# First V pair ahead of the first row maximum, unit 1's Q and K as a pair in slots 0 to 3, and ones written by GpSimd, in an adaLN transformer block on one Trainium2 core

## The chip, the core and the metric

The program runs on one core of one Trainium2 chip. The metric is device time in microseconds (us) of one execution. The engines are TensorE (PE in the profile; PEld is its weight load), VectorE (DVE), ScalarE (ACT), GpSimd (POOL) and SyncE (SP). SP computes nothing here: it issues DMAs in program order, and GpSimd issues some too. Every engine runs its own instruction list in order and meets the others only through semaphores.

## The reference, cut to what matters

Four batches of 512 tokens with 512 channels go through an attention part and a feed-forward part, both with adaptive layer norm. The change concerns only the start of the attention part.

```
mod = (silu(c) @ wmod).reshape(4, 6, 1, 512); sa, ca, ga, sb, cb, gb = its six parts
h = layernorm(x) * (1 + ca) + sa
q, k, v = (h @ W.T + b) for Wq, Wk, Wv, as 32 heads of 16 channels
att = softmax(mask(q k^T / 4)), causal;   x = x + ga' * ((att v) @ Wo.T + bo)
h = layernorm(x) * (1 + cb) + sb;         x = x + gb' * ffn(h)      (base product, low-rank experts, router)
```

## The kernel before, in words

**Units, slots, heads.** The 32 heads of a batch are cut into four units of 8 heads, so the attention phase has 16 units (batch by unit). A unit takes 12 slots. While slot k of unit o runs, two things are worked on side by side: the scores of unit o (L415), their exponentials on ScalarE (L625) and the mask on GpSimd, and the row maxima of unit o + 1 (product at L397, masked maximum on VectorE at L675). Three slots make one index j of 0 to 3, which stands for two heads, one in each half of the partitions; so slots 0 to 2 need the rows of j = 0, slots 3 to 5 those of j = 1, and so on. Unit -1 is the ramp: its 12 slots do row maxima of unit 0 only. Scores may start once the maxima of the first six slots have been turned (L438), copied to MT (L616) and sent by SP into rows of QS (L884, `sp_max_rows`, issued at slot 7); PE waits for them at slot 0 of unit 0.

**Precision in two parts.** Weights and activations are kept as a high and a low fp32r part, and a product is three partial products. Weights arrive raw; ScalarE writes the high part (`act_part`, L1476) and VectorE the low part (`dve_part`, L1515). `SLICES` says in which order the five slices of the weights are loaded and split, and `s_wlo` counts the low parts done. Unit 0 needs only the first 128 columns of Wq and Wk.

**Projections.** Q, K and V go through the two PSUM banks PJ. A "fill" is one bank's content, numbered from 0. A *single* (`pe_single`) is 12 full-height matmuls into one bank. A *pair* (`pe_pair_step`) fills both banks by 24 steps of two half-height matmuls (64 rows each, two at a time in the array); `spread` deals the steps out over slots, and a pair begins only when both banks have been emptied (`s_pjf`). A V fill is emptied by ScalarE alone (L594), a Q or K fill by ScalarE (high part into QE or KE, L589) and then VectorE (low part, L711), which counts `s_pjf`. In the slot functions of the ramp ScalarE and VectorE handle a Q or K fill ahead of that slot's maxima.

**The shuffle.** QE and KE are single buffers. Their rows are brought into head order in QS and KS by DMA: for unit 0 in 48 small DMAs (L854), one for each of Q and K, each j, each of three row blocks and each half of the partitions, half of them issued by SP and half by GpSimd (`first_shuffles`); for every later unit in 12 large DMAs (L877, `sp_heads`), by SP alone except for unit 1, where GpSimd issues 4 of them. QE and KE of unit 1 may be written only when all first rows of unit 0 have landed (`wait_first_rows` in `act_q`).

**The ramp before.** PE does the singles Q and K of unit 0 (fills 0, 1), then in slot 0 the singles Q and K of unit 1 (fills 2, 3), then the maxima of slot 0. Slots 1 and 2 hold V pair (0, 1) (fills 4, 5), slots 4 and 5 V pair (2, 3), slots 8 to 11 the pair Q and K of unit 2. GpSimd fills one half of AO with ones, and SP, behind its 24 shuffle DMAs, copies them into the rows of KS that meet the maximum rows (L1599).

Of the kernel before, what the change touches and what calls it, by code (L numbers as in the profile page):

```python
# [16 lines left out]
F32 = mybir.dt.float32  # L17
# [10 lines left out]
FT = KT  # L28
# [8 lines left out]
SHIFT_ROWS = 3 * HD  # L37
# [48 lines left out]
def pair_groups(o, last):  # L86


    if o < -1:
        return []  # L90
    if o < 0:
        return [((("v", (0, 0)), ("v", (0, 1))), 2, spread([(1, 0), (2, 0)])),
                ((("v", (0, 2)), ("v", (0, 3))), 4, spread([(4, 0), (5, 0)])),
                ((("q", 2), ("k", 2)), 6, spread([(8, 0), (9, 0), (10, 0), (11, 0)]))]
    u = o % FT
    if last and u:
        return []
    groups = []
    for n, (vh, tt, slots) in enumerate(V_PAIRS[u]):
        groups.append(((("v", (vh, tt)), ("v", (vh, tt + 1))), 2 * n, spread([(k, h) for k in slots for h in range(2)])))  # L100
    f = (u + 3) % FT
    slots = (8, 10, 11, 12, 14) if u > 1 else (10, 11, 12, 14)
    groups.append(((("q", f), ("k", f)), 4 if u < 2 else 2, spread([(k, h) for k in slots for h in range(2)])))
    return groups


def pair_number(kinds, o):

    kind, arg = kinds[0]
    if o < 0:  # L110
        return 2 if kind == "q" else arg[1] // 2
    before = (0, 3, 4, 6)[o % FT] + 8 * (o // FT) + 3
    return before + (len(V_PAIRS[o % FT]) if kind == "q" else (arg[1] // 2 if o % FT == 0 else 0))
# [19 lines left out]
def singles_at(o, k, last):  # L133

    if o == -1 and k == 0:
        return [("q", 1, 0), ("k", 1, 1)]
    if o % FT == 1 and not last and o >= 0:
        return [("x", kt, offset) for kt, offset in X_SLOTS.get(k, ())]
    if last and o >= 2:
        return {5: [("m", 2 * o - 2, 0)], 6: [("m", 2 * o - 1, 1)]}.get(k, [])  # L140
    return []
# [65 lines left out]
def adaln_block_kernel(nc, x, WqT, WkT, WvT, bqkv_cols, WoT, bo, WbT, b_base, loraAT, loraBT, bias_prior, active,  # L207
# [9 lines left out]
    with ctx:  # L217
# [91 lines left out]
        s_k = [sem(f"s_k{n}") for n in range(FT)]  # L309
        s_qg, s_kg = [sem(f"s_qg{n}") for n in range(2)], [sem(f"s_kg{n}") for n in range(2)]  # L310
        s_mrow = [sem(f"s_mrow{n}") for n in range(2)]
        s_ao = [sem(f"s_ao{n}") for n in range(2)]
        s_id, s_one, s_init = sem("s_id"), sem("s_one"), sem("s_init")
        s_ones = sem("s_ones")
# [87 lines left out]
        def pe_score_part(pe, b, o, k, h, part):  # L402

            f, j, s = o % 4, k // 3, k % 3
            if part == 0:
                if 4 * b + o == 0 and k == 0:
                    pe.wait_ge(s_ones, 32)
                if k % 6 == 0:
                    pe.wait_ge(s_mrow[k // 6], at(b, 128, 32 * (o + 1)))
                pe.wait_ge(s_ex[h], at(b, 48, 12 * o + k))  # L410
                if h == 1 and k in (2, 8):
                    pe.wait_ge(s_mtd, min(8 * b + 2 * o + (2 if k == 2 else 3), 2 * NU))
            i, off = SCORE_PARTS[s][part]
            n = L - 128 * i
            mm = nc.tensor.matmul(ST[h][:, off:off + n], KS[rows(h, 50), f, j, i * 128:(i + 1) * 128],  # L415
                                  QS[rows(h, 50), f, j, 128 * i:L], start=True, stop=True)
            if part == len(SCORE_PARTS[s]) - 1:
                mm.then_inc(s_st_[h], 1)
# [87 lines left out]
        def pe_singles(pe, b, o, k, last):  # L506
            for kind, arg, offset in singles_at(o, k, last):
                if kind == "x":
                    pe.wait_ge(s_xh, at(b, 4, 4 * (o // 4) + 8))
                if o == -1:  # L510
                    pe.wait_ge(s_wlo, {"q": 3, "k": 4}[kind])
                pe_single(pe, b, kind, arg, fill_base(o, last) + offset)

        def pe_pair_step(pe, b, kinds, oo, fill, n):


            if n == 0:
                for par in range(2):
                    pe.wait_ge(s_pjf[par], at(b, 10, fill // 2))
                if oo == -1:  # L520
                    pe.wait_ge(s_wlo, 5 if kinds[0][0] == "v" else 4)
            if n == PAIR_STEPS // 2:
# [282 lines left out]
        def pool_slot(pool, b, o, k, last=False):  # L805
# [5 lines left out]
            for kind, arg, fill, oo in ended(o, k, last):  # L811
                pool_aux(pool, b, kind, arg, fill, oo)
                if kind in "qk" and oo < 0 and arg < 2:
                    sp_heads(pool, b, kind, unit_of(oo, arg), fill, "gpsimd")
            if final and k in FINAL and k < 10:
# [17 lines left out]
        def wait_rows(eng, b, o, kinds="qk"):  # L833

            f, bb = o % 4, o // 4
            for kind in kinds:
                eng.wait_ge((s_q if kind == "q" else s_k)[f], 96 * (b + bb + 1) - (96, 32, 0, 0)[f])
                if f == 1 and b + bb == 0:
                    eng.wait_ge((s_qg if kind == "q" else s_kg)[f], 32)

# [5 lines left out]

        def first_heads(eng, kind, g, h):


            E, S, parts = (QE, QS, (0, 1, 0)) if kind == "q" else (KE, KS, (0, 0, 1))  # L850
            lo, hi = FIRST_HEADS[g]
            for j in range(lo, hi):
                for r, part in enumerate(parts):
                    eng.dma_start(S[64 * h + 16 * r:64 * h + 16 * r + 16, 0, j, :].bitcast(F32),  # L854
                                  E[64 * h + j:64 * h + 64:4, part, :].bitcast(F32)).then_inc(s_first[kind][g][h], 16)

        def first_shuffles(eng, h):

            for fill, kind in enumerate("qk"):
                eng.wait_ge(s_pjf[fill], 1)  # L860
                first_heads(eng, kind, 0, h)
            for g in range(1, len(FIRST_HEADS)):
                for kind in "qk":
                    first_heads(eng, kind, g, h)

        def sp_heads(sp, b, kind, o, fill, share="all"):

            E, S, s_rows, parts = (QE, QS, s_q, (0, 1, 0)) if kind == "q" else (KE, KS, s_k, (0, 0, 1))
            f = o % 4
            if share == "gpsimd":  # L870
                s_rows = s_qg if kind == "q" else s_kg
            sp.wait_ge(s_pjf[fill % 2], at(b, 10, fill // 2 + 1))
            for r, part in enumerate(parts):
                for h in range(2):
                    if share != "all" and (share == "gpsimd") != (h == 1 and r < 2):
                        continue
                    sp.dma_start(S[64 * h + 16 * r:64 * h + 16 * r + 16, f, :, :].rearrange("p j t -> p (j t)")  # L877
# [23 lines left out]
        def sp_slot(sp, b, o, k, last=False):  # L901
# [7 lines left out]
            for kind, arg, fill, oo in early + (ended(o, k, last) if 4 * b + o or k else []):  # L909
                if kind in "qk":  # L910
                    sp_heads(sp, b, kind, unit_of(oo, arg), fill, "sync" if oo < 0 and arg < 2 else "all")
            if k == 11 and not first:
# [55 lines left out]

        SLICES = [(WQ, 0, 128), (WK, 0, 128), (WQ, 128, D), (WK, 128, D), (WV, 0, D)]
        raw_of = {id(W): r for W, r in zip((WQ, WK, WV), raw_w)}  # L970
# [458 lines left out]
        def _(pe):  # L1429
# [27 lines left out]
            for fill, (kind, kt) in enumerate([("q", 0), ("k", 0)]):  # L1457
                pe.wait_ge(s_wlo, fill + 1)
                pe_single(pe, 0, kind, 0, fill)
            pe.wait_ge(s_init, 1)  # L1460
            phase_a(pe, pe_slot)
# [8 lines left out]
        def _(act):  # L1470
# [11 lines left out]
            for kt in range(KT):  # L1482
                act.wait_ge(s_x0, kt + 1)
                act.wait_ge(s_hl, max(kt - 1, 0))
                nc.scalar.activation(HF[:, kt % 2, :], XB[kt][:, :], ACT.Identity, scale=mod_col(1, kt, 0, 0),
                                     bias=mod_col(0, kt, 0, 0)).then_inc(s_hf0, 1)
            for fill, kind in enumerate("qk"):
                act_part(fill + 2)
                act_q(act, 0, kind, 0, fill)
            act_part(4)  # L1490
            phase_a(act, act_slot)
# [6 lines left out]
        def _(dve):  # L1498
# [30 lines left out]
            for kt in range(KT):  # L1529
# [5 lines left out]
                if kt == 1:  # L1535
                    dve_part(1)
            for fill, kind in enumerate("qk"):
                dve_part(fill + 2)
                dve_aux(dve, 0, kind, 0, fill, -2)
            dve_part(4)  # L1540
# [15 lines left out]
        def _(pool):  # L1556
            nc.gpsimd.memset(neg_half[:, :], -0.5)
            nc.gpsimd.memset(AO[:, 0, :, :], 1.0).then_inc(s_one, 1)
            nc.gpsimd.memset(ident[:, :], 0.0).then_inc(s_id, 1)
            pool.wait_ge(s_id, 1)  # L1560
            nc.gpsimd.affine_select(out=ident[:, :], in_=ident[:, :], compare_op=ALU.not_equal, fill=1.0, base=0,
                                    pattern=[[-1, 128]], channel_multiplier=1).then_inc(s_id, 1)
            pool_rstd(pool, 0, 0)
            nc.gpsimd.memset(tri[:, :], 0.0).then_inc(s_id, 1)
# [12 lines left out]
        def _(sp):  # L1577
# [18 lines left out]
            first_shuffles(sp, 0)  # L1596
            sp.wait_ge(s_one, 1)
            for h in range(2):
                sp.dma_start(KS[64 * h + SHIFT_ROWS:64 * h + SHIFT_ROWS + 2, :, :, :].rearrange("p f j t -> p (f j) t")  # L1599
                             .bitcast(F32), AO[0:2, 0, :, :].rearrange("p q c -> p (q c)").unsqueeze(1).to_broadcast([2, 4 * FT, L]))\  # L1600
                    .then_inc(s_ones, 16)
            phase_a(sp, sp_slot)
# [49 lines left out]
```

## Time and profile before

| | us |
|---|---|
| median of 3 runs | 577.27 |
| lowest, highest | 577.11, 578.33 |
| the profiled execution | 574.94 |
| its span on the core | 573.2 |
| mean granted clock of TensorE | 0.961 of full |

The span runs from the first to the last instruction; the execution's own time has 1.74 us around it. All terms are worked out inside the span.

### The profile page before, as it was taken

How to read it: one execution, taken by the hardware profiler on the slowest of the kernel's cores; microseconds unless marked ns; L12 is line 12 of the kernel's file. 1: busy time of each engine (PE TensorE's matmuls, PEld its weight loads, DVE VectorE, ACT ScalarE, POOL GpSimd, SP SyncE). 2: the span in 40 equal slices, each digit the busy share in tenths (PEclk: the TensorE clock that was granted, in tenths of full speed). 3: DMA queues.
4: the chain of work that ended last, by engine and by line, in shares of the span. 5: the costliest groups of instructions: out<-in, count | busy, mean ns of one | idle time of the engine just before them, and what ended most of it. 6: DMA issues, size and time to landing. Idle time of an engine off the chain costs nothing. (4 is left out here: it accounts for less than half of the span.)

```text
span 573.2 us, 12728 instructions
## 1 busy us (share of the span) xinstructions
PE 520.3 (91%) x4532; PEld 364.0 (63%) x4532; DVE 454.0 (79%) x1495; ACT 303.2 (53%) x607; POOL 181.7 (32%) x359
## 2 busy tenths in 40 slices
PE   3818899999999999999999999989989988999996
PEld 1517676566766567667666676644535777878884
DVE  4827879998988988998988888786754798778754
ACT  1601457666666866765767666665866033314040
POOL 2260123522322623232262323223644461333200
PEclk9968899999999999999999999986979998999999
DMA  8636262863954759549285484568945442404012
GB/s 286 247 111 102 36 80 45 162 90 58 117 73 61 100 125 114 73 62 114 52 104 75 61 116 81 72 92 259 292 159 169 107 137 37 141 8 150 16 73 75
DMA packets 48281, 62.09 MB, mean 108 GB/s; under 512 B 8824, under 2 KB 24504, under 8 KB 48218
## 3 DMA queue, kind: packets, MB, share of 16 engines
q1 hardware_dynamic: 47258, 59.96, 52.2%
q0 software_dynamic: 960, 1.31, 0.9%
q8 instruction: 37, 0.61, 0.5%
q14 instruction: 26, 0.21, 0.2%
HBM read 26.91 MB, written 8.66 MB: 62 GB/s over the span
## 5 line engine op out<-in xcount | busy, mean ns | idle before, releaser
L675 DVE CUSTOM_DVE_ANT_0 bank<-bank,tri 128x512 f32<-128x512 f32 (+3 forms) x512 | 241.1, 512 | 38.7 <-PE bank L397 34.6
L625 ACT ACTIVATE PR<-bank 128x512 f32<-128x512 f32 (+1 forms) x384 | 192.0, 528 | 75.7 <-PE bank L415 72.4
L789 POOL TENSOR_SCALAR_AFFINE_SELECT PR<-PR 128x256 f32<-128x256 f32 x256 | 97.8, 417 | 267.6 <-ACT PR L625 267.6
L397 PE MATMUL bank<-KS,QS 48*128 48x512 f32 (+3 forms) x512 | 142.5, 339 | 6.4 <-DVE MB L675 5.6
L415 PE MATMUL bank<-QS,KS 50*128 50x512 f32 (+3 forms) x512 | 138.1, 355 | 5.9 <-ACT PR L625 4.0
L476 PE MATMUL bank<-HT,WQ 64*128 64x512 f32 (+1 forms) x360 | 105.0, 400 | 2.8 <-DVE HT L1533 2.7
L397 PEld LDWEIGHTS bank<-KS,QS 48*128 48x128 f32 x512 | 87.6, 190 | 27.4 <-DVE MB L675 10.0
L476 PE MATMUL bank<-HT,WK 64*128 64x512 f32 (+1 forms) x360 | 104.3, 399 | 0.0
L415 PEld LDWEIGHTS bank<-QS,KS 50*128 50x128 f32 x512 | 82.1, 190 | 20.9 <-ACT PR L625 13.9
L455 PE MATMUL bank<-PR,V 128*17 128x512 f32 (+3 forms) x1024 | 86.2, 457 | 0.0
L480 PE MATMUL bank<-WV,HT 64*128 64x256 f32 x768 | 64.5, 298 | 15.3 <-issue 11.2
L675 DVE DVE_READ_ACCUMULATOR2_ANT MB<- 128x1 f32 x512 | 72.0, 141 | 0.0
L480 PEld LDWEIGHTS bank<-WV,HT 64*128 64x128 f32 x768 | 56.6, 197 | 20.5 <-issue 14.6
L476 PEld LDWEIGHTS bank<-HT,WQ 64*128 64x128 f32 (+1 forms) x360 | 59.7, 186 | 13.6 <-PE bank L476 3.5
L476 PEld LDWEIGHTS bank<-HT,WK 64*128 64x128 f32 (+1 forms) x360 | 60.0, 186 | 2.5
L455 PEld LDWEIGHTS bank<-PR,V 128*17 128x17 f32 x1024 | 24.4, 99 | 52.3 <-issue 48.5
L1049 PE MATMUL bank<-WB,H 128*128 128x512 f32 x192 | 48.4, 402 | 0.0
L1049 PE MATMUL bank<-WO,AT 128*128 128x512 f32 x192 | 46.5, 395 | 0.0
L1049 PEld LDWEIGHTS bank<-WB,H 128*128 128x128 f32 x192 | 36.1, 193 | 7.4
L1049 PEld LDWEIGHTS bank<-WO,AT 128*128 128x128 f32 x192 | 35.4, 188 | 7.7 <-issue 0.4
L631 ACT ACTIVATE OE<-bank 128x512 f32<-128x512 f32 x32 | 19.1, 597 | 27.6 <-PE bank L466 19.1
L1360 POOL TENSOR_TENSOR X<-X,GBO 128x512 f32<-128x512 f32 x16 | 22.3, 1403 | 15.6 <-DMA X<-in_x 15.3
(132 smaller groups left out, 543.5 us busy)
## 6 DMA issues: line engine op xcount, KB each, us to landing
QS<-QE SPq DMA_DIRECT2D x88, 128.0 KB, 4.7
KS<-KE SPq DMA_DIRECT2D x88, 128.0 KB, 6.6
ao_dram<-AO SPq DMA_DIRECT2D x16, 256.0 KB, 3.6
wm_late<-in_wmod SPq DMA_DIRECT2D x8, 512.0 KB, 7.1
AON<-ao_dram SPq DMA_DIRECT2D x4, 1024.0 KB, 9.2
X<-in_x SPq DMA_DIRECT2D x16, 256.0 KB, 7.2
out<-T SPq DMA_DIRECT2D x16, 256.0 KB, 2.0
XH<-in_x SPq DMA_DIRECT2D x3, 1024.0 KB, 8.5
```

Of the source, the lines that this page charges most:

```text
L397: mm = nc.tensor.matmul(MX[ring_bank[entry]][:, off:off + n], QS[rows(h, 48), f, j, qb * 128:(qb + 1) * 128], KS[rows(h, 48), f, j, 0:n], ...
L415: mm = nc.tensor.matmul(ST[h][:, off:off + n], KS[rows(h, 50), f, j, i * 128:(i + 1) * 128], QS[rows(h, 50), f, j, 128 * i:L], start=True, ...
L455: mm = nc.tensor.matmul(PO[32 * h4:32 * h4 + VW, 128 * i:L], V[:, i, head, :], PR[:, gi, h4, BLK_OFF[i]:BLK_OFF[i] + L - 128 * i], start=( ...
L476: return nc.tensor.matmul(dst[:, :], W[wi][tile, kt, arg * 128:(arg + 1) * 128], HT[hi][tile, kt, :], start=start, stop=stop)
L480: return nc.tensor.matmul(dst[:, 0:256], HT[hi][tile, kt, tt * 128:(tt + 1) * 128], WV[wi][tile, kt, vh * 256:(vh + 1) * 256], start=start ...
L625: nc.scalar.activation(PR[:, gi, 2 * h + jj, FILL_OFF[s]:FILL_OFF[s] + n], ST[h][:, 0:n], ACT.Exp, scale=HD ** -0.5).then_inc(s_ex[h], 1)
L631: nc.scalar.activation(OE[:, :], PO[:, :], ACT.Copy).then_inc(s_oe, 1)
L675: last = nc.vector.tensor_tensor_reduce(out=bank_[:, off:off + n], in0=bank_[:, off:off + n], in1=tri[:, L - n:L], scale=1.0, scalar=NEG, ...
L789: last = nc.gpsimd.affine_select(out=part, in_=part, compare_op=ALU.is_ge, fill=0.0, base=0, pattern=[[0, 2], [1, 128]], channel_multiplie ...
L1049: mm = nc.tensor.matmul(dst[:, :], act_parts[hi][:, kt, tt * 128:(tt + 1) * 128], w_parts[wi][:, kt, :], start=(kt == 0 and n == 0), stop= ...
L1360: nc.gpsimd.tensor_tensor(X1[:, n % 2, tt, :], X1[:, n % 2, tt, :], GBO[:, :], ALU.add).then_inc(s_xb, 1)
```

## The change

PE does V pair (0, 1) right behind the singles of unit 0, ahead of the first row maximum, as fills 2 and 3. Q and K of unit 1 are no longer singles but a pair (fills 4, 5) dealt over slots 0 to 3 of the ramp, and V pair (2, 3) takes slots 4 to 6. Wv is loaded and split third instead of fifth. The first shuffles of Q and K begin when the high part is written, and only those of the low part wait for VectorE; they are issued by one j at a time. Unit 1's 12 shuffle DMAs are all issued by SP. KS is filled with ones by four memsets on GpSimd at the very start, ahead of `pool_rstd`, and the ones' copy by SP, the memset of AO and the wait of the scores for them go.

```diff
@@ pair_groups, the ramp (o < 0) @@
-        return [((("v", (0, 0)), ("v", (0, 1))), 2, spread([(1, 0), (2, 0)])),
-                ((("v", (0, 2)), ("v", (0, 3))), 4, spread([(4, 0), (5, 0)])),
+        return [((("q", 1), ("k", 1)), 2, spread([(0, 0), (1, 0), (2, 0), (3, 0)])),
+                ((("v", (0, 2)), ("v", (0, 3))), 4, spread([(4, 0), (5, 0), (6, 0)])),
                 ((("q", 2), ("k", 2)), 6, spread([(8, 0), (9, 0), (10, 0), (11, 0)]))]
...
@@ singles_at @@
-    if o == -1 and k == 0:
-        return [("q", 1, 0), ("k", 1, 1)]
...
@@ pe_pair_step @@
                 if oo == -1:
-                    pe.wait_ge(s_wlo, 5 if kinds[0][0] == "v" else 4)
+                    pe.wait_ge(s_wlo, 3 if kinds[0][0] == "v" else 5)
...
@@ pool_slot @@
-                if kind in "qk" and oo < 0 and arg < 2:
-                    sp_heads(pool, b, kind, unit_of(oo, arg), fill, "gpsimd")
...
@@ first_shuffles @@
+            eng.wait_ge(s_ones, FT)
             for fill, kind in enumerate("qk"):
+                eng.wait_ge((s_qhi, s_khi)[fill], 1)
+                first_head(eng, kind, 0, h, (0,))
                 eng.wait_ge(s_pjf[fill], 1)
-                first_heads(eng, kind, 0, h)
-            for g in range(1, len(FIRST_HEADS)):
+                first_head(eng, kind, 0, h, (1,))
+                first_head(eng, kind, 1, h)
+            for j in (2, 3):
                 for kind in "qk":
-                    first_heads(eng, kind, g, h)
+                    first_head(eng, kind, j, h)
...
@@ order of the weights, and TensorE @@
-        SLICES = [(WQ, 0, 128), (WK, 0, 128), (WQ, 128, D), (WK, 128, D), (WV, 0, D)]
+        SLICES = [(WQ, 0, 128), (WK, 0, 128), (WV, 0, D), (WQ, 128, D), (WK, 128, D)]
+        FIRST_V = (("v", (0, 0)), ("v", (0, 1)))
...
                 pe_single(pe, 0, kind, 0, fill)
+            for n in range(PAIR_STEPS):
+                pe_pair_step(pe, 0, FIRST_V, -1, 2, n)
             pe.wait_ge(s_init, 1)
...
@@ ScalarE @@
+            act_part(2)
             for fill, kind in enumerate("qk"):
-                act_part(fill + 2)
                 act_q(act, 0, kind, 0, fill)
-            act_part(4)
+                act_part(fill + 3)
+            act.wait_ge(s_init, 1)
+            for n, (kind, arg) in enumerate(FIRST_V):
+                act_v(act, 0, *arg, n + 2)
...
@@ VectorE @@
-            for fill, kind in enumerate("qk"):
-                dve_part(fill + 2)
-                dve_aux(dve, 0, kind, 0, fill, -2)
+            dve_aux(dve, 0, "q", 0, 0, -2)
+            dve_part(2)
+            dve_aux(dve, 0, "k", 0, 1, -2)
+            dve_part(3)
             dve_part(4)
...
@@ GpSimd @@
-            nc.gpsimd.memset(AO[:, 0, :, :], 1.0).then_inc(s_one, 1)
...
+            for f in range(FT):
+                nc.gpsimd.memset(KS[:, f, :, :].bitcast(F32), 1.0).then_inc(s_ones, 1)
             pool_rstd(pool, 0, 0)
...
@@ SyncE @@
             first_shuffles(sp, 0)
-            sp.wait_ge(s_one, 1)
-            for h in range(2):
-                sp.dma_start(KS[64 * h + SHIFT_ROWS:64 * h + SHIFT_ROWS + 2, :, :, :].rearrange("p f j t -> p (f j) t")
-                             .bitcast(F32), AO[0:2, 0, :, :].rearrange("p q c -> p (q c)").unsqueeze(1).to_broadcast([2, 4 * FT, L]))\
-                    .then_inc(s_ones, 16)
```

`first_head` is `first_heads` for a single j, with a choice of the high or the low half; the waits that count the rows of unit 1 follow from SP issuing all of them.

## Rows read from the trace of the kernel before

**Rows 1.** The page: span and, in 40 slices of the span, TensorE's busy tenths and clock.
```profile
span 573.2 us, 12728 instructions
...
PE   3818899999999999999999999989989988999996
...
PEclk9968899999999999999999999986979998999999
```

**Rows 2.** Timeline of TensorE: start, duration, instruction, idle before it and its releaser.
```profile
30.33 0.67 PE L397 MATMUL bank<-KS,QS 48*128 48x512 f32 x3
...
43.47 2.93 PE L480 MATMUL bank<-WV,HT 64*128 64x256 f32 x24 [11.20 <-issue]
...
46.46 1.90 PE L480 MATMUL bank<-WV,HT 64*128 64x256 f32 x24
...
49.61 0.33 PE L480 MATMUL bank<-WV,HT 64*128 64x256 f32 x1
...
54.68 0.28 PE L438 MATMUL bank<-ident,NM 128*32 128x128 f32 x1
...
62.12 0.39 PE L415 MATMUL bank<-QS,KS 50*128 50x512 f32 x1
```

**Rows 3.** Timeline of ScalarE, 19 to 43 us.
```profile
19.24 1.47 ACT L1476 ACTIVATE WQ<-PR 128x1536 fp32r<-128x1536 f32 x1
22.25 0.69 ACT L589 ACTIVATE QE<-bank,bcol 128x512 fp32r<-128x512 f32 x1 [1.54 <-PE bank L476]
...
37.85 0.69 ACT L589 ACTIVATE QE<-bank,bcol 128x512 fp32r<-128x512 f32 x1 [10.36 <-DMA QS<-QE]
41.90 0.69 ACT L589 ACTIVATE KE<-bank,bcol 128x512 fp32r<-128x512 f32 x1 [3.36 <-DMA KS<-KE]
```

**Rows 4.** Timeline of the queues of SyncE (SPq): start, time of issuing, DMAs.
```profile
36.18 3.75 SPq L854 DMA_DIRECT2D KS<-KE  x6
...
41.51 6.35 SPq L877 DMA_DIRECT2D QS<-QE  x4
...
67.31 3.80 SPq L877 DMA_DIRECT2D QS<-QE  x6
71.16 4.88 SPq L877 DMA_DIRECT2D KS<-KE  x6
```

**Rows 5.** Timeline of VectorE, 3 to 44 us.
```profile
3.75 0.17 DVE L1500 TENSOR_SCALAR silu_c<-silu_c 128x16 f32<-128x16 f32 x1 [3.75 <-ACT silu_c L1472]
...
26.02 0.74 DVE L711 SCALAR_TENSOR_TENSOR KE<-bank,bcol,KE 128x512 fp32r<-128x512 f32 x1
27.53 2.29 DVE L1515 TENSOR_TENSOR WV<-PR,WV 128x2048 fp32r<-128x2048 f32 x1 [0.76 <-ACT WV L1476]
...
42.62 0.75 DVE L711 SCALAR_TENSOR_TENSOR KE<-bank,bcol,KE 128x512 fp32r<-128x512 f32 x1 [3.30 <-ACT KE L589]
43.29 0.56 DVE L675 CUSTOM_DVE_ANT_0 bank<-bank,tri 128x384 f32<-128x384 f32 x1
```

**Rows 6.** Busy time by stretch: PE, PEld, DVE, ACT, POOL; clock, DMA share, GB/s.
```profile
49.60:62.10 12.50, 11.44 (x118) 9.42 (x120) 10.56 (x47) 0.93 (x3) 0.00 (x0) 1.00 0.35 48
...
80.00:81.00 1.00, 1.00 (x15) 0.90 (x16) 0.59 (x4) 0.65 (x2) 0.00 (x0) 1.00 0.33 39
```

**Rows 7.** Timeline of GpSimd, first 11 us.
```profile
0.86 0.52 POOL L1558 MEMSET AO<- 128x512 f32 x1
1.32 0.20 POOL L1559 MEMSET ident<- 128x128 f32 x1
1.75 0.29 POOL L1561 TENSOR_SCALAR_AFFINE_SELECT ident<-ident 128x128 f32<-128x128 f32 x1 [0.23 <-POOL ident L1559]
8.22 1.02 POOL L796 TENSOR_TENSOR rstd<-veps,neg_half 128x4 f32<-128x4 f32 x1 [6.18 <-DVE veps L732]
...
10.11 0.60 POOL L1568 MEMSET V<- 128x128 f32 x1
```

**Rows 8.** The chain that ended last, in order of time, from 409 us.
```profile
410.33 6.30 DMA QS<-MT
```

More of the change, by code:

```diff
@@ L110, in pair_number @@
     if o < 0:
-        return 2 if kind == "q" else arg[1] // 2
-    before = (0, 3, 4, 6)[o % FT] + 8 * (o // FT) + 3
+        return 2 * arg - 1 if kind == "q" else arg[1]
+    before = (0, 3, 4, 6)[o % FT] + 8 * (o // FT) + 4
     return before + (len(V_PAIRS[o % FT]) if kind == "q" else (arg[1] // 2 if o % FT == 0 else 0))
@@ L309, in adaln_block_kernel @@
         s_k = [sem(f"s_k{n}") for n in range(FT)]
-        s_qg, s_kg = [sem(f"s_qg{n}") for n in range(2)], [sem(f"s_kg{n}") for n in range(2)]
         s_mrow = [sem(f"s_mrow{n}") for n in range(2)]
         s_ao = [sem(f"s_ao{n}") for n in range(2)]
-        s_id, s_one, s_init = sem("s_id"), sem("s_one"), sem("s_init")
+        s_id, s_init = sem("s_id"), sem("s_init")
         s_ones = sem("s_ones")
@@ L405, in pe_score_part @@
             if part == 0:
-                if 4 * b + o == 0 and k == 0:
-                    pe.wait_ge(s_ones, 32)
                 if k % 6 == 0:
@@ L509, in pe_singles @@
                     pe.wait_ge(s_xh, at(b, 4, 4 * (o // 4) + 8))
-                if o == -1:
-                    pe.wait_ge(s_wlo, {"q": 3, "k": 4}[kind])
                 pe_single(pe, b, kind, arg, fill_base(o, last) + offset)
@@ L836, in wait_rows @@
             for kind in kinds:
-                eng.wait_ge((s_q if kind == "q" else s_k)[f], 96 * (b + bb + 1) - (96, 32, 0, 0)[f])
-                if f == 1 and b + bb == 0:
-                    eng.wait_ge((s_qg if kind == "q" else s_kg)[f], 32)
+                eng.wait_ge((s_q if kind == "q" else s_k)[f], 96 * (b + bb + (f > 0)))
         def wait_first_rows(eng, g, kinds="qk"):
@@ L845, in wait_first_rows, with first_head, sp_heads @@
                     eng.wait_ge(s_first[kind][g][h], 48 * (FIRST_HEADS[g][1] - FIRST_HEADS[g][0]))
-        def first_heads(eng, kind, g, h):
+        def first_head(eng, kind, j, h, halves=(0, 1)):
             E, S, parts = (QE, QS, (0, 1, 0)) if kind == "q" else (KE, KS, (0, 0, 1))
-            lo, hi = FIRST_HEADS[g]
-            for j in range(lo, hi):
-                for r, part in enumerate(parts):
+            for r, part in enumerate(parts):
+                if part in halves:
                     eng.dma_start(S[64 * h + 16 * r:64 * h + 16 * r + 16, 0, j, :].bitcast(F32),
-                                  E[64 * h + j:64 * h + 64:4, part, :].bitcast(F32)).then_inc(s_first[kind][g][h], 16)
+                                  E[64 * h + j:64 * h + 64:4, part, :].bitcast(F32))\
+                        .then_inc(s_first[kind][min(j, 2)][h], 16)
         def first_shuffles(eng, h):
+            eng.wait_ge(s_ones, FT)
             for fill, kind in enumerate("qk"):
+                eng.wait_ge((s_qhi, s_khi)[fill], 1)
+                first_head(eng, kind, 0, h, (0,))
                 eng.wait_ge(s_pjf[fill], 1)
-                first_heads(eng, kind, 0, h)
-            for g in range(1, len(FIRST_HEADS)):
+                first_head(eng, kind, 0, h, (1,))
+                first_head(eng, kind, 1, h)
+            for j in (2, 3):
                 for kind in "qk":
-                    first_heads(eng, kind, g, h)
-        def sp_heads(sp, b, kind, o, fill, share="all"):
+                    first_head(eng, kind, j, h)
+        def sp_heads(sp, b, kind, o, fill):
             E, S, s_rows, parts = (QE, QS, s_q, (0, 1, 0)) if kind == "q" else (KE, KS, s_k, (0, 0, 1))
             f = o % 4
-            if share == "gpsimd":
-                s_rows = s_qg if kind == "q" else s_kg
             sp.wait_ge(s_pjf[fill % 2], at(b, 10, fill // 2 + 1))
@@ L874, in sp_heads @@
                 for h in range(2):
-                    if share != "all" and (share == "gpsimd") != (h == 1 and r < 2):
-                        continue
                     sp.dma_start(S[64 * h + 16 * r:64 * h + 16 * r + 16, f, :, :].rearrange("p j t -> p (j t)")
@@ L910, in sp_slot @@
                 if kind in "qk":
-                    sp_heads(sp, b, kind, unit_of(oo, arg), fill, "sync" if oo < 0 and arg < 2 else "all")
+                    sp_heads(sp, b, kind, unit_of(oo, arg), fill)
             if k == 11 and not first:
```

## The prediction

> **What bounds the kernel now.** I read the page first, for the shape of the whole: over nearly all of the span TensorE is at eight or nine tenths, except for one slice near the start, where it is at one tenth and its clock at six [rows 1]. So the steady part is set by TensorE's instruction list, and the change touches none of that; only the ramp is open. Then I read TensorE's timeline of the ramp: behind the first maxima (from 30.33) it stands still for 11.20 us and starts V pair (0, 1) at 43.47 [rows 2]. The releaser is given as "issue", which says nothing, so I went by the program: the pair's first step waits until both PJ banks are empty, and they hold Q and K of unit 1. ScalarE's timeline has who is late: it waits 10.36 us for shuffle DMAs before it may overwrite QE and 3.36 us more before KE, at 41.90 [rows 3]. The queue's timeline says why: SP issues small shuffle DMAs at 3.75 us for six, the last six from 36.18 to 39.93 [rows 4], and the last rows land 1.97 us later. Behind KE come ScalarE's 0.69, VectorE's 0.75 (42.62 to 43.37) and then TensorE; VectorE, which handles this ahead of slot 1's maxima, stands too and reaches them at 43.29 [rows 3, 5].
>
> From there to unit 0 nothing starves for a DMA. V pair (2, 3) starts at 49.61, the first maximum rows are turned at 54.68, and slot 0 of unit 0 begins at 62.12 [rows 2]. In these 12.50 us TensorE is busy 11.44 and VectorE 10.56 [rows 6], so the stretch is set by work, with the two engines near each other. The slots behind 62.12 use each other and no fixed time, so what the start of slot 0 of unit 0 gains, the end gains. I forecast that start.
>
> **Part by part. Ones from GpSimd.** Four memsets of 2048 elements per partition go ahead of `pool_rstd`, one of 512 goes. The nearest rows are AO, 512 elements in 0.52, and ident, 128 in 0.20 [rows 7]: a slope of 0.32/384 = 0.83 ns an element, so 4 x (0.20 + 1920 x 0.00083) = 7.2 us. They start at about 1.6 (the affine select now ends at 2.04, less the AO memset's 0.46) and end at 8.8, where rstd now starts at 8.22 [rows 7]: 0.6 late. Of that some 0.4 is hidden, because the first modulation on ScalarE waits in that stretch also for its own two weight casts, so I charge 0.2 (an estimate). Bounds: at AO's gross rate (0.52/512 = 1.02 ns) the four take 8.3 and rstd is 1.7 late; at that of the strided memset of V, 128 elements in 0.60 [rows 7], they take 38.4 us, but that one writes every 17th word, so the contiguous rows are the nearer ones. Below nothing this term can't go.
>
> **Wv third.** ScalarE's cast of Wv (2048 columns) takes the place of that of Wq's rest, 1.47 for 1536, which ran at 19.24 without any wait [rows 3]. It grows by a third, some 0.5, and ends by about 21.4, before TensorE has finished Q of unit 0 (ScalarE waited 1.54 for it until 22.25 [rows 3]): hidden. VectorE then does Q's low part, Wv's 2.29 [rows 5], and K's low part. From 23.1: Q 0.75 to 23.8, Wv to 26.1, K to 26.8, where it now ends at 26.76 [rows 5]: no loss. Wq's and Wk's rests follow, less than 2.29 each [rows 5], and end by about 30.5; the pair Q, K of unit 1 wants them only behind slot 0's maxima.
>
> **V pair moved.** It waits for K's low part (bank 1 empty), so TensorE starts it at 26.9. At full clock half of it takes 1.90 [rows 2], the whole 3.8 with slack, until 30.5; the first maxima now begin at 30.33 [rows 2], so they keep their place. What it displaces, the single Q and K of unit 1, goes into slots 0 to 3, where it lies under the shuffle and under VectorE's maxima. Its cover is the wait until about 41.6; without it the pair would cost most of the 7.4 us from 54.68 to 62.12, in which the pair of unit 2 runs [rows 2]. Two V evictions on ScalarE, 0.66 the two, end at 31.2, when the pair may start. VectorE's maxima take 10.56/8 = 1.3 us a slot [rows 6], so those of slots 0 to 3 end near 37 with some waits, and TensorE's pair with them. So all of slots 0 to 3 is done before the rows have landed; in the trace of before only slot 0 was.
>
> **The shuffle, which sets the resume.** SP's 24 issues at 3.75/6 = 0.62 [rows 4] take 15.0. They now start behind VectorE's low part of Q and have a hole ahead of K. In the new order they start behind ScalarE's high part: 22.94 plus 0.2 of the late start = 23.1, and without a hole, as K's high part is there at 25.9 and SP gets to it at 26.9. So they end at 38.1 in place of 39.93: 1.8 to 1.9 us earlier. KE is free at 40.0, and TensorE resumes at 43.47 - 1.9 = 41.6, with V pair (2, 3) instead of V pair (0, 1). Bounds of this term: 1.2 (the hole alone) to 2.4.
>
> **From the resume to unit 0.** At the pace of before, 12.5 us [rows 2]: slot 0 of unit 0 at 54.1. Onto this comes the clock: the half of V pair (0, 1) that ran behind the stall took 2.93 where the next took 1.90 [rows 2], and the page shows the clock down in those slices [rows 1]. Now TensorE stands from some 37.6 to 41.6, again idle, so I charge 1.0 again (bounds 0, if the clock stays up, and 1.7, if VectorE can't take it up, since in this stretch it has just 1.9 us of slack [rows 6]). V pair (2, 3) over three slots instead of two only evens VectorE out: nothing, within 0.3 either way. Slot 0 of unit 0 at 55.1.
>
> **Unit 1's rows, a wait that moves up behind this.** All 12 large DMAs are SP's. GpSimd's four cost SP four more issues of 0.63. Where nothing slow is ahead, twelve take 8.7 us to issue [rows 4], and from 67.31 all have left the engines by 80.3, where the DMA share falls [rows 6]: 13 us. In the new order Q's low part is ready at about 39.7, so these rows are there at 52.7, ahead of 55.1: 2.4 us of cover. The maximum rows (L884) stand behind them on SP: turned at 41.6 + 5.1 + 1.0 = 47.7 [rows 2], issued at about 48.3, two issues. The one such transfer that shows in the chain took 6.30 [rows 8]; with it they come at 54.9 to 55.6, so at the edge; I charge nothing and keep 0 to 1.2.
>
> By the Trainium skill, "DMA: Bandwidth & Descriptors", section "Issuing engines are not separate DMA queues", DMAs from several engines share the same 16 engines and a second issuer saves only issue time. By it, the four DMAs moved to SP would cost the four issues, 2.5 us, all inside that cover, and nothing in the transfers.
>
> **The ones' DMA removed.** In the trace of before SP took 6.35 for four large issues right behind it, against 3.80 for six later [rows 4], so the removal helps the queue; it lands in nothing that was late, so I count no gain beyond the pace assumed above. The scores' wait for it was long over.
>
> **Sum.** 62.12 - (43.47 - 1.9 + 12.5 + 1.0) = 7.0 us. The profiled execution of 574.94 becomes 567.9. It lies 2.33 below the median of 577.27; taking the same 7.0 off the median gives 570.3. A measurement of this kernel tells apart about 0.2%, 1.2 us.
>
> **Rivals.** (1) *The rows or the maximum rows come late*, so SP's queue takes the place of the stall. For it: twelve issues in SP alone, and 2.4 us of cover is thin; at the pace of 41.51 (1.59 an issue [rows 4]) they would take 19 us, until 58.7. Against: that pace was seen only beside the ones' copy, and never later. A partial form costs 1 to 4 us: gain 3 to 6, time 571.3 to 574.3. 15%. (2) *The clock stays up, or a later dip goes with it*: gain 8 to 10, time 567.3 to 569.3. For it, that TensorE now works until 37; against, that it was down in the slices of the idle time before [rows 1]. 16%. (3) *Slower: the memsets hold up the layer norm.* They are on the path that starts everything, and nothing behind rstd has slack. The point at which this decides is 7.0 + 0.4 = 7.4 us of delay at rstd, so memsets of 14 us, 1.7 ns an element. The contiguous rows give 0.83 to 1.02, V's 4.7 [rows 7]; at V's the kernel would be 31 - 7 = 24 us slower, at 594. 5%. (4) *The memsets hold VectorE off*: the small tensor_scalar at 3.75 [rows 5] would wait for the memset in flight, up to 1.8 us, and everything behind it comes up to 1.4 us later: gain 5.6, time 571.7. 6%, in the forecast's wings. The Trainium skill has this as a rule, "SBUF — State Buffer", section "Who interferes with whom": VectorE's two-port modes (tensor_scalar can be one) and GpSimd lock each other out for a whole instruction; no row shows a memset of this length beside one. (5) *The change moves nothing*, because some fixed time sets unit 0 anyway: nothing in 49.6 to 62.1 waits for a DMA. 2%.
>
> **Numbers.** The forecast, gain 6 to 8 (569.3 to 571.3), has 56%. Faster by over 0.2% are the forecast, rivals 1, 2 and 4: 93%, of which I take 2 off for mishaps unseen, 91%; within 0.2%: 3%; slower: 6%. The range of 8 in 10 runs from 567.3, all of rival 2, to 572.8, the better half of rival 1 and all of 4.
>
> **What would show it.** TensorE: L480 right behind L476 at about 27, the first L397 near 30.5, then a hole of about 4 us in place of 11.2, ending at 41.6 with L480. ScalarE: QE of unit 1 at 38, KE at 40.0. GpSimd: four memsets of 1.8, rstd at 8.8. SP: first L854 at 23.1, last ending at 38.1; L877 as twelve issues from 39.7 at about 0.7 each. Slot 0 of unit 0 (first L415) at 55.1, and no wait of L415 or L397 on a DMA there. The lengths from there to the end should be as before, 511 us. I am wrong if memsets last over 2.1 us each, if L877's issues drag again, or if L415 waits for QS<-MT.

## The result, and the profile after

| | before | changed |
|---|---|---|
| median of 20 runs, us | 578.50 | 575.99 |
| lowest, highest | 574.92, 581.89 | 570.34, 577.16 |
| ratio, 95% interval | | 0.9944 (0.9925 to 0.9962) |
| profiled execution, its span | 574.94, 573.2 | 577.16, 575.4 |

The change gains 0.56%, about 3.2 us (2.5 by the bare medians), where 7.0 was forecast, and 575.99 lies above both the forecast (569.3 to 571.3) and the wider range (up to 572.8). The two profiled executions stand the other way round: the one of before is at the fast end of its 20 runs, the changed one at the slow end of its own. So stages are compared below, and a second profile of each kernel follows in e5 and e6.

The first view is VectorE's timeline of the changed kernel, 3 to 16 us. It answers to the first row of [rows 5]:

```profile
2.97 5.63 DVE L1495 TENSOR_SCALAR silu_c<-silu_c 128x16 f32<-128x16 f32 x1 [2.97 <-ACT silu_c L1464]
8.63 0.25 DVE L1497 RECIPROCAL silu_c<-silu_c 128x16 f32<-128x16 f32 x1
...
12.45 0.17 DVE L725 TENSOR_SCALAR veps<-lnm 128x4 f32<-128x4 f32 x1
```

GpSimd's timeline of the same kernel, which answers to [rows 7]:

```profile
1.53 7.04 POOL L1559 MEMSET KS<- 128x2048 f32 x4
12.70 1.02 POOL L789 TENSOR_TENSOR rstd<-veps,neg_half 128x4 f32<-128x4 f32 x1 [4.14 <-DVE veps L725]
```

Here is most of the miss. An addition on 16 elements that took 0.17 us lasts 5.63: it begins at 2.97, during the first memset, and ends at 8.60, when the last of the four has ended at 8.57. The memsets themselves are as forecast, 1.8 us each, and GpSimd is free at 8.57; but VectorE is late, so GpSimd waits 4.14 us for veps and rstd starts at 12.70 in place of 8.22. A busy row can hide a wait: the page counts these 5.63 us as VectorE's work.

The timelines of ScalarE and TensorE answer to [rows 3] and [rows 2]:

```profile
20.76 1.45 ACT L1477 ACTIVATE HF<-bank,modT 128x512 f32<-128x512 f32 x2 [5.33 <-DVE modT L1520]
...
46.39 0.69 ACT L582 ACTIVATE QE<-bank,bcol 128x512 fp32r<-128x512 f32 x1 [10.17 <-PE bank L471]
46.97 0.68 ACT L582 ACTIVATE KE<-bank,bcol 128x512 fp32r<-128x512 f32 x1
```

```profile
17.02 1.89 PE L1437 MATMUL bank<-PR,silu_c 128*4 128x256 f32 x16
...
32.01 3.45 PE L475 MATMUL bank<-WV,HT 64*128 64x256 f32 x48 [1.72 <-DVE KE L704]
37.67 0.70 PE L394 MATMUL bank<-KS,QS 48*128 48x512 f32 x2 [2.21 <-DMA KS<-KE]
...
48.62 2.33 PE L475 MATMUL bank<-WV,HT 64*128 64x256 f32 x24 [2.03 <-DVE QE L704]
...
62.63 0.46 PE L394 MATMUL bank<-KS,QS 48*128 48x512 f32 x1 [0.87 <-issue]
62.75 0.72 PE L410 MATMUL bank<-QS,KS 50*128 50x512 f32 x2
```

The first modulation starts at 20.76; in the first profile of before it was at 15.45, so the ramp is 5.3 us late from here. V pair (0, 1) then runs as foreseen, behind the unit's singles (with 1.72 of waiting for K's low part) and 3.45 long. The 11.20 us of standing are gone: in their place are 2.21 ahead of the first maximum, waiting for rows of K, 2.03 ahead of V pair (2, 3), and 0.87 ahead of unit 0. Note that ScalarE no longer waits for a DMA before QE of unit 1, but for TensorE's pair. Unit 0 starts at 62.75, against 62.12 in [rows 2].

SP's queue of the changed kernel answers to [rows 4]:

```profile
28.35 3.77 SPq L842 DMA_DIRECT2D QS<-QE  x6
32.16 4.59 SPq L842 DMA_DIRECT2D KS<-KE  x6
...
47.89 4.88 SPq L866 DMA_DIRECT2D QS<-QE  x6
52.81 3.81 SPq L866 DMA_DIRECT2D KS<-KE  x6
56.67 9.78 SPq L873 DMA_DIRECT2D QS<-MT  x3
```

Unit 1's twelve issues take 8.7 us, as in steady state and as forecast, but they start at 47.89, and the maximum rows behind them at 56.67, although ScalarE had them ready at 54.74.

### The profile page after: what moved, and what is told of

The parts are those of the page before. It is cut to its first block and busy times, and to the rows that moved or that the text cites. A ratio compares the mean times of both kernels' runs of the same rounds, so it can differ in the third digit from the quotient of the medians.

```text
span 575.4 us, 12777 instructions
## 1 busy us (share of the span) xinstructions
PE 527.3 (92%) x4556; PEld 369.5 (64%) x4556; DVE 460.6 (80%) x1495; ACT 303.6 (53%) x607; POOL 186.4 (32%) x358
## 3 DMA queue, kind: packets, MB, share of 16 engines
q1 hardware_dynamic: 47510, 60.35, 52.1%
## 5 line engine op out<-in xcount | busy, mean ns | idle before, releaser
L410 PE MATMUL bank<-QS,KS 50*128 50x512 f32 (+3 forms) x512 | 139.6, 359 | 3.9 <-ACT PR L618 3.6
L471 PE MATMUL bank<-HT,WQ 64*128 64x512 f32 (+1 forms) x372 | 110.1, 405 | 1.6 <-DVE HT L1528 1.5
L471 PE MATMUL bank<-HT,WK 64*128 64x512 f32 (+1 forms) x372 | 109.3, 404 | 0.0
L410 PEld LDWEIGHTS bank<-QS,KS 50*128 50x128 f32 x512 | 82.8, 192 | 18.2 <-ACT PR L618 13.0
L450 PE MATMUL bank<-PR,V 128*17 128x512 f32 (+3 forms) x1024 | 87.5, 463 | 0.0
L471 PEld LDWEIGHTS bank<-HT,WQ 64*128 64x128 f32 (+1 forms) x372 | 62.5, 189 | 11.1 <-PE bank L471 4.1
L471 PEld LDWEIGHTS bank<-HT,WK 64*128 64x128 f32 (+1 forms) x372 | 62.8, 189 | 3.8
```

Source lines behind the costliest of these rows:

```text
L450: mm = nc.tensor.matmul(PO[32 * h4:32 * h4 + VW, 128 * i:L], V[:, i, head, :], PR[:, gi, h4, BLK_OFF[i]:BLK_OFF[i] + L - 128 * i], start=( ...
L471: return nc.tensor.matmul(dst[:, :], W[wi][tile, kt, arg * 128:(arg + 1) * 128], HT[hi][tile, kt, :], start=start, stop=stop)
```

## The experiments

All ratios are to the kernel before, on the same chip, with 95% intervals. They ran on two chips, so experiments are best set against each other by these ratios.

**e1: the memsets alone, on the kernel before.**

```diff
+            for f in range(FT):
+                nc.gpsimd.memset(KS[:, f, :, :].bitcast(F32), 1.0).then_inc(s_kset, 1)
             pool_rstd(pool, 0, 0)
...
```

SP and GpSimd also wait for the four memsets before their first shuffles, which begin long after.

> The kernel before with one thing added: the four memsets of KS ahead of pool_rstd, as in the changed kernel. It computes the same. My theory (memsets hold VectorE off): the small tensor_scalar on silu_c is again held until the fourth memset ends near 8.6 us, the first modulation on ScalarE starts near 20.8 us in place of 15.45, and the kernel is 5.3 us slower than before, +0.9%. Rival (VectorE's late start is due to something else of the change, such as the order of the weights or of the DMAs): the tensor_scalar runs at once at 3 to 4 us and the time is that of before within 0.5 us, or 0.6 us later by rstd alone.

Measured: 583.46 against 579.12, ratio 1.0071 (1.0046 to 1.0097), so 4.1 us slower, somewhat under the 5.3. The profiled execution was the fastest of the twelve (578.86; ten of the others lie between 582.18 and 584.85), and in it the addition got past the end of the first memset and through at the end of the second:

```profile
2.99 2.58 DVE L1500 TENSOR_SCALAR silu_c<-silu_c 128x16 f32<-128x16 f32 x1 [2.99 <-ACT silu_c L1472]
```

The first modulation is at 17.53 there. The cost belongs to the memsets and to nothing else of the change. That the hold was longer in e1's slower runs would fit their times, but none of them was profiled.

**e2: the memsets behind rstd.** The loop over `f` moved behind the memset of V.

> The changed kernel with the four memsets of KS moved behind the memset of V, so behind pool_rstd. My theory: VectorE starts its silu operations at about 3.8 us as in the kernel before, the first modulation starts at 15.5, everything in the ramp moves up by 5.3 us, and the kernel is 5 us faster than the changed one and 7 to 8 us faster than before (ratio about 0.986). The memsets now run at about 10.7 to 17.8 us beside VectorE's casts of HT; if a cast is held for one memset this takes back up to 1.8 us. Rival (memsets hold the layer norm only through rstd): 0.6 us faster than the changed kernel.

Measured: 574.44, ratio 0.9908 (0.9876 to 0.9939): 5.3 us faster than before, where 7 to 8 were expected, and 1 to 2 faster than the changed kernel, with intervals that overlap. The silu operations run at 3.06 and rstd at 8.68, but the hold went elsewhere. VectorE's normalization, four in 2.16 us otherwise, becomes:

```profile
10.82 2.33 DVE L730 TENSOR_SCALAR XH<-XH,lnm,rstd 128x512 f32<-128x512 f32 x1
13.07 2.10 DVE L730 TENSOR_SCALAR XH<-XH,lnm,rstd 128x512 f32<-128x512 f32 x1
```

```profile
12.81 2.08 POOL L1565 MEMSET KS<- 128x2048 f32 x1
14.84 2.07 POOL L1565 MEMSET KS<- 128x2048 f32 x1
```

(The second and third memset, in GpSimd's timeline.) The first of the two is held through the first memset and ends at 13.15, with the second under way; the next is held until 15.17, with the third under way. So here each was let in behind one memset. My theory held for VectorE being blocked beside a memset, but I had looked for the collision only at the casts of HT; it came at the operation just behind rstd, and the first modulation is at 20.01 again.

**e3: the addition of silu on ScalarE, memsets at the start.**

```diff
+            act.wait_ge(s_e, 1)
+            nc.scalar.activation(silu_c[:, 1, :, :], silu_c[:, 1, :, :], ACT.Copy, bias=1.0).then_inc(s_d1, 1)
...
-            nc.vector.tensor_scalar(silu_c[:, 1, :, :], silu_c[:, 1, :, :], 1.0, None, ALU.add).then_inc(s_d1, 1)
```

> The changed kernel with the one held operation, the addition of 1 in silu, moved from VectorE to ScalarE; the memsets stay at the start. Theory A (only some forms of VectorE's operations are held, tensor_scalar among them; reciprocal, tensor_tensor and bn_stats are not): reciprocal runs at about 3.5, bn_stats from about 4.5, and only the small tensor_scalar for veps waits, until about 8.6; rstd starts at 8.8, the kernel is about 4.5 us faster than the changed one. Theory B (a memset on GpSimd holds every operation of VectorE on SBUF): the reciprocal is held until 8.6 in the same way and the time stays that of the changed kernel within 0.5 us.

Measured: 572.23, ratio 0.9875 (0.9836 to 0.9913), 7 us faster than before and 3.5 to 4 faster than the changed kernel, where 4.5 were expected. VectorE in e3, beside the same 7.04 us of memsets:

```profile
3.27 0.25 DVE L1497 RECIPROCAL silu_c<-silu_c 128x16 f32<-128x16 f32 x1 [3.27 <-ACT silu_c L1466]
3.55 0.17 DVE L1499 TENSOR_TENSOR silu_c<-silu_c 128x16 f32<-128x16 f32 x1
3.83 0.48 DVE L1501 MEMSET bank<- 128x512 f32 x1
4.23 0.63 DVE L718 BATCH_NORM_STATS2 lnw<-XH 128x6 f32<-128x512 f32 x1
...
8.24 0.34 DVE L725 TENSOR_SCALAR veps<-lnm 128x4 f32<-128x4 f32 x1
```

Theory A: reciprocal, tensor_tensor and bn_stats run at full speed beside a memset; only tensor_scalar is held (veps until 8.58, 0.34 in place of 0.17; the same operation took 0.62 in e9 and 0.83 in e10, and each time ended with the last memset). By the Trainium skill, "SBUF — State Buffer", section "Who interferes with whom", tensor_scalar can use a two-port mode and then shares a locked port pair with GpSimd, and a tensor_tensor contends only with GpSimd instructions that read SBUF, which a memset does not. The trace agrees as far as it goes: the tensor_scalar was held and the tensor_tensor was not; which mode either used no run shows. What comes back by moving one instruction of 0.2 us is about as much as the whole change had gained.

**e4: the schedule alone, ones by SP's DMAs.** Without the memsets of KS, with AO's memset, the two broadcast DMAs behind `first_shuffles(sp, 0)` and the wait of the scores for them; the first shuffles wait for no ones.

> The changed kernel with the ones of KS brought by SP's two DMAs from AO, as in the kernel before, and no memset of KS: the schedule part of the change alone. My theory: no late start (first modulation at 15.5), so faster than the changed kernel by up to 5 us; but the ones' DMAs stand ahead of unit 1's twelve large DMAs on SP, which took 1.59 us an issue there, so unit 1's rows come late: twelve issues take some 13 us instead of 8.7, and slot 0 of unit 0 loses 1 to 4 us of it. Against e2 (ones by late memsets): 1 to 4 us slower if the ones' DMA drags the queue, equal within 0.7 us if it does not.

Measured: 573.45, ratio 0.9902 (0.9864 to 0.9940). The start is not late (first modulation at 16.84), TensorE resumes at 43.23, but then:

```profile
43.23 1.70 PE L477 MATMUL bank<-WV,HT 64*128 64x256 f32 x24 [2.53 <-issue]
...
59.51 0.76 PE L394 MATMUL bank<-KS,QS 48*128 48x512 f32 x1 [4.34 <-issue]
```

```profile
40.18 1.49 SPq L1596 DMA_DIRECT2D KS<-AO  x2
42.00 6.92 SPq L867 DMA_DIRECT2D QS<-QE  x6
...
52.80 12.11 SPq L874 DMA_DIRECT2D QS<-MT  x4
```

(TensorE's and SP's timelines of e4.) TensorE stands 4.34 us ahead of unit 0, and ScalarE 3.61 for rows of unit 1's K. Issues of unit 1's Q right behind the ones take 6.92 for six, against 4.88 without them. The nearest comparison is e3, which has the ones by memset and nearly the same start (first modulation at 16.73): there TensorE resumes 1.20 later than in e4, stands only 0.78, and begins unit 0's slot 1.08 earlier. So the profile has the loss of rival 1: the copy of the ones is an expensive neighbour, and taking it off SP's queue is worth more than the nothing that I counted. By time e3 is ahead of e4 by 0.3% with intervals that overlap, so that gain is not settled. Nor did e4 come out slower than e2, as I had expected: it is 1 us faster by the medians and equal by the ratios, since e2 has its own loss at the start.

**e5 and e6: both kernels again, unchanged.**

> The kernel before once more, unchanged, for a second profile. Its first profiled execution (574.94) is among its fastest (574.92 to 581.89). If its start was a lucky one, this profile has the first modulation on ScalarE 1 us or more behind 15.45 and TensorE's 16 matmuls of the modulation at 1.9 us in place of 1.17, as in e3 and e4. If not, it repeats 15.45 within 0.2 and the spread of the times comes from later stages. Ratio to before: 1.

> The changed kernel once more, unchanged, for a second profile. In e1 the small tensor_scalar got through after the second memset, in the first profile of the changed kernel only after the fourth. Theory: how many memsets it waits for varies from one execution to the next, by 1.8 us each; then this profile shows a hold of 2.6 to 5.6 us that ends at the end of one of the four. Rival: the hold is fixed by the program, and it is again 5.63.

e5: ratio 1.0006 (0.9975 to 1.0036), profiled at 578.98. The first modulation is at 15.52, so that guess fell; but its ramp is slower than in the first profile:

```profile
43.79 0.69 ACT L589 ACTIVATE KE<-bank,bcol 128x512 fp32r<-128x512 f32 x1 [4.54 <-DMA KS<-KE]
```

```profile
45.36 2.93 PE L480 MATMUL bank<-WV,HT 64*128 64x256 f32 x24 [13.01 <-issue]
...
65.09 0.39 PE L415 MATMUL bank<-QS,KS 50*128 50x512 f32 x1
```

(ScalarE's and TensorE's timelines of e5.) Rows of K land 1.9 us later, TensorE stands 13.01 us, the second half of the V pair takes 2.93 where it took 1.90 (the granted clock is still 0.50 from 48 to 51 us), and unit 0 starts at 65.09 in place of 62.12. This execution is near the median of before and the first one is not, so the stall that the change attacks is probably larger, as a rule, than in [rows 2]; two profiles can't say more. e6: ratio 0.9927 (0.9905 to 0.9950), profiled at 575.41. The hold is the rival's, as long as before, and the first modulation again at 20.76 (VectorE's and TensorE's timelines of e6):

```profile
2.98 5.61 DVE L1495 TENSOR_SCALAR silu_c<-silu_c 128x16 f32<-128x16 f32 x1 [2.98 <-ACT silu_c L1464]
```

```profile
62.42 0.47 PE L394 MATMUL bank<-KS,QS 48*128 48x512 f32 x1 [2.07 <-issue]
62.55 0.71 PE L410 MATMUL bank<-QS,KS 50*128 50x512 f32 x2
```

Against 65.09 the changed kernel's ramp is 2.3 to 2.5 us ahead, which goes with the timed 3.2; against the fast 62.12 it looked like nothing. In e6 the granted clock stayed at 1.00 behind the resume (the V pair's first half took 1.69 where the first profile's took 2.33). TensorE was ready for unit 0 at 60.35, 1.4 earlier than there, and began only 0.2 earlier: in the changed kernel it is the rows of unit 1 and the maximum rows that set this start.

**e7: sixteen short memsets.**

```diff
             for f in range(FT):
-                nc.gpsimd.memset(KS[:, f, :, :].bitcast(F32), 1.0).then_inc(s_ones, 1)
+                for j in range(4):
+                    nc.gpsimd.memset(KS[:, f, j, :].bitcast(F32), 1.0).then_inc(s_ones, 1)
```

> The changed kernel with KS filled by 16 memsets of 512 elements instead of four of 2048, at the same place. Theory A (VectorE gets its turn at the end of a memset, by chance or by order): with short ones the tensor_scalar gets in within 1 to 2 of them, so is held 0.5 to 1.5 us, and the kernel is 2 to 4 us faster than the changed one. Theory B (it is held as long as GpSimd has memsets queued): it is held until the sixteenth ends, near 9 to 9.9 us, and the time is that of the changed kernel or up to 1 us more.

Measured: 576.32, ratio 0.9946 (0.9913 to 0.9978). VectorE's timeline of e7 and, under it, GpSimd's:

```profile
3.01 6.07 DVE L1495 TENSOR_SCALAR silu_c<-silu_c 128x16 f32<-128x16 f32 x1 [3.01 <-ACT silu_c L1464]
```

```profile
1.52 7.52 POOL L1560 MEMSET KS<- 128x512 f32 x16
```

Theory B in this profile: held past some twelve ends of memsets, until the sixteenth, and the time is that of the changed kernel. So cutting them short didn't help. Two of its eight runs (572.48, 572.59) lie 3 to 5 us under the others, as two of the changed kernel's 20 do (570.34, 571.41, 3 us or more under the rest); an earlier slip through, as in e1's profile, would explain them, but none of these was profiled.

**e8: e3 with four of unit 1's DMAs on GpSimd.** `sp_heads(pool, ..., "gpsimd")` in `pool_slot` and its waits restored, on top of e3.

> e3 (addition of silu on ScalarE) with four of unit 1's twelve large DMAs issued by GpSimd again, as in the kernel before. If SP's queue of twelve issues is what makes the maximum rows late (TensorE stood 0.78 us ahead of the first scores in e3), they are issued some 2 us earlier, that wait goes, and the kernel is 0.8 us faster than e3. Rival (the transfers on the 16 engines set it, not the issues): the wait stays, within 0.3 us of e3.

Measured: 571.59, ratio 0.9867 (0.9841 to 0.9893), within 0.7 us of e3. The maximum rows are issued at 50.70 in place of 52.44, yet TensorE begins unit 0's slot at 58.21, against 58.43 in e3, and stands 1.48 us ahead of it (0.78 in e3):

```profile
58.21 0.46 PE L395 MATMUL bank<-KS,QS 48*128 48x512 f32 x1 [1.48 <-issue]
```

(TensorE's timeline of e8.) Issuing 1.7 us earlier moved the start by 0.2, so it isn't the issues that set it; that it is the transfers is what is left. By the Trainium skill, "DMA: Bandwidth & Descriptors", section "Issuing engines are not separate DMA queues", a second issuer saves only issue time; e8 agrees.

**e9: e3 with the first rows of K ahead of Q's j = 1.**

```diff
                 first_head(eng, kind, 0, h, (1,))
-                first_head(eng, kind, 1, h)
-            for j in (2, 3):
+            for j in (1, 2, 3):
```

> e3 (addition of silu on ScalarE) with the shuffle's order changed: the rows of K for j = 0 are issued right behind those of Q for j = 0, ahead of the rows of Q for j = 1. In e3 TensorE stood 2.04 us ahead of the first maximum for rows of K, the pair Q, K of unit 1 started that much later and ended at 42.2, and only then could ScalarE empty it. If this late pair sets the resume and the start of unit 1's transfers, the first maximum comes 1.5 to 2 us earlier, the eviction of Q of unit 1 some 1.5 us earlier (then bound by the landing of the rows), and the kernel is 0.5 to 1.5 us faster than e3. Rival (the landing of the last rows at about 42.4 sets the resume, whatever the pair does): ScalarE's KE of unit 1 stays near 42.8 and the time is that of e3 within 0.4 us.

Measured: 571.32, ratio 0.9874 (0.9851 to 0.9897). The profile moves as expected:

```profile
31.33 0.70 PE L394 MATMUL bank<-KS,QS 48*128 48x512 f32 x2 [0.29 <-DMA KS<-KE]
43.32 2.93 PE L475 MATMUL bank<-WV,HT 64*128 64x256 f32 x24 [4.53 <-issue]
...
56.36 0.39 PE L410 MATMUL bank<-QS,KS 50*128 50x512 f32 x1
```

(TensorE's timeline of e9.) The first maximum comes 2.1 us earlier than in e3, ScalarE's QE of unit 1 waits for a DMA again (39.86), and unit 0 starts at 56.36 without a wait, 2.2 us ahead of e3's profile, of which 0.4 is an earlier first modulation. The median is 0.9 us ahead of e3's, but the ratios to before are equal (0.9875 and 0.9874), so by time no gain over e3 is shown. Its span, 568.9, is the shortest of the profiles, taken in the fastest of its six runs.

**e10: e9 with e8's sharing.**

> e9 with four of unit 1's large DMAs issued by GpSimd, as in e8: the version that should beat both kernels. If the rows' transfers on the 16 engines set slot 0 of unit 0, as e8 says, they now start 1.5 us earlier and the wait of 1.48 there shrinks to under 0.5: 0.5 to 1.5 us faster than e8, ratio about 0.985. If it equals e9 and e8 within 0.4 us, something else sets slot 0 of unit 0.

Measured: 571.77, ratio 0.9871 (0.9846 to 0.9896), equal to e9 and e8. The 0.5 to 1.5 us over e8 did not come. With e9's order unit 0 no longer waited for rows in SP's queue, and it doesn't in e10's profile either, so sharing has nothing left to give; there unit 0 starts at 58.24, with TensorE resumed at 44.24 (43.32 in e9) and at a granted clock of 0.50 from 45 to 50 us. e3, e8, e9 and e10 are all 1.2 to 1.3% faster than before and some 0.7% faster than the changed kernel, and can't be told apart by time; e9 is the simplest whose profile shows no wait at unit 0.

## Why the prediction was wrong, by its own steps

**What bounds the kernel: right.** Unit 0's start is what the ramp passes on, within about 1.6 us: from the first score (L415, L410) to the end of the span it is 511.1 us in the first profile of before, 512.1 in e5, 512.7 and 511.2 in the two of the changed kernel, 512.2 in e3, 512.5 in e9.

**Ones from GpSimd: the step that failed.** I priced what the memsets do to rstd, 0.6 us, and got their length right (7.04 against 7.2). What they do to VectorE I had as rival 4, on the right instruction, but at one memset's length, a loss of 1.4 us, and gave it 6%. In both profiles of the changed kernel the hold lasts until the run of memsets ends: 5.63 and 5.61 us. e1 shows the cost by itself, 4.1 us of time; e3 shows that it goes when that one instruction moves. By the Trainium skill, "SBUF — State Buffer", section "Who interferes with whom", the one that comes second is blocked for the whole instruction of the other, and that led me to one memset. The measurements go further: held for a row of four or sixteen (the changed kernel, e7), until the second of four (e1), and for one each in e2. When it is the one and when the other stays open.

**A second loss there.** The first modulation came 5.31 late, though rstd only 4.48. TensorE's 16 matmuls of the modulation took 1.89 us; in the first profile of before the same 16 took 1.17, where the engine had gone straight from one group to the next, and 1.61 in e5, where it had stood 0.34 ahead of the four transposes before them. In e3, e4, e8 and e9 it had stood 0.7 to 1.1 us in the same place, and they took 1.89 as well. So this part can't be put down to the memsets' hold alone.

**V pair moved, Wv third: right.** It starts at 32.01, which is the forecast 26.9 plus the late start, and the weights it needs are split by then.

**The shuffle: half right.** SP's 24 issues took 16.0 against 15.0, one of them 1.43 long. What I got wrong is the first maximum: "they keep their place" took no account of the new order, in which K's first rows stand behind three more issues of Q. It waited 2.21 for them (2.04 in e3, 0.29 in e9). The pair of unit 1 starts behind that maximum, partly at half clock (granted 0.50 from 40 to 42 us, where TensorE had stood 2.21 before it; e9, where it had stood 0.29, has 1.00 all through its pair's first slots, 34 to 37 us), ended at 46.4, and was itself what ScalarE waited for: the cover I had put at 4 us was gone. Resume: 48.62, which is 1.9 more than the forecast with the late start taken off. Not all of it is the pair's: e9, whose pair is early, resumes at 43.32, still 1.0 more than the forecast's 41.6 with its own later start of 0.7, and its issues run from 23.93 to 40.22, 16.3 us. So by e9 about 1.0 is the shuffle, sized too short, and the other 0.9 the late pair.

**Unit 1's rows: right in size, wrong in margin.** Twelve issues in 8.7 us, as said. But the forecast let Q's rows go 2 us ahead of K's, while both were released together by the late pair, so the 2.4 us of cover were spent: 0.87 us of wait in the changed kernel, 2.07 in e6, none in e9, 4.34 where the ones' DMA is ahead (e4). This is rival 1 in a small form: in the changed kernel TensorE's pace no longer sets unit 0's start.

**The sum again.** Unit 0 at 55.1 forecast, 62.75 measured. The late start gives 5.1 (5.3 less the 0.2 charged), the later resume 1.9, the rest, 0.65, is the wait of 0.87 for unit 1's transfers and the maximum rows, less some 0.4 by which TensorE's work behind the resume was shorter than charged. In e9, with the hold and the late pair undone, unit 0 starts at 56.36, where the forecast's 55.1 plus that profile's later first modulation (16.35 for 15.65) gives 55.8. That this is within 0.6 us is partly luck: the resume is 1.0 late there and the stretch behind it 13.04 long for 13.5, and the two offset each other.

**The base.** The sum was made against an execution with a fast ramp: 62.12, where e5 has 65.09 with a stall 1.8 longer. The gain was counted from that start, and the resume at 41.6 was worked out from the same early landing, so how far the two offset each other is open. It also means that e3's gain of 7 us, the very figure of the forecast, is no proof of the sum: e3's unit 0 starts at 58.56, 3.5 later than the 55.1 forecast, and the kernel before it is compared with is mostly slower than [rows 2].

## What to carry to other kernels

Before putting a long run of GpSimd memsets at an idle place, look at what VectorE does beside it by kind of operation: one small tensor_scalar on a critical chain waited for the whole run, and moving it to ScalarE gave back about as much as the whole change had gained. When issues are reordered for an earlier start, follow the one that the next engine needs first, not the last. And profile the kernel before twice when the stage in question depends on DMA landings: one fast execution moved the start of unit 0 by 3 us.

## What the runs showed of the hardware that was not expected

- A tensor_scalar of VectorE on 16 elements lasted 5.61 to 6.07 us beside back-to-back memsets on GpSimd, four or sixteen, and 0.17 without them, while reciprocal, tensor_tensor and bn_stats were not slowed. In e2 each of two tensor_scalars took 2.1 to 2.3 us, about one memset's time, for 0.55; in e1 the one on 16 elements took 2.58 and ended with the second memset.
- The memsets suffer too: in e2 two took 2.08 and 2.07 us, where the four of the changed kernel took 1.81.
- TensorE's group of 16 small matmuls took 1.89, 1.61 or 1.17 us, the shortest where the engine had not stood before and the longest where it had stood 0.7 us or more, and the granted clock was 1.00 in all of these stretches. What slowed them is not in the clock's record.
- Large DMAs behind two broadcasts that write into two partitions each were issued at 1.15 us each (e4), at 0.81 otherwise in the same place.
